# Products of ones ahead of TensorE's waits in an attention and mixture-of-experts layer

## The edit

Products of a 128x128 bf16 matrix of ones with itself are written, and never read, into PSUM: 30 into bank 2 ahead of the waits for the values before the first step; 20 into the bank that the next scores will use, ahead of each of the 11 waits for placed maxima; and 3 into that bank ahead of the scores in every other step of tiles 0 to 5 (58 steps). The products ahead of the prelude become a call of the same helper.

```diff
+FILL_START, FILL_SET, FILL_STEP = 30, 20, 3
...
             pe.wait_ge(ones_ready, 1)
-            for n in range(WARM):
-                pe.matmul(ps[:, 5, 0:P], ones_b[:, :], ones_b[:, :], start=True, stop=True)
+
+            def multiply_ones(bank, times):
+
+                for n in range(times):
+                    pe.matmul(ps[:, bank, 0:P], ones_b[:, :], ones_b[:, :], start=True, stop=True)
+
+            multiply_ones(5, WARM)
             pe.wait_ge(consts, 1)
...
                 i, heads = B_UNITS[u]
                 if u >= 2:
                     pe.wait_ge(exped, u - 1)
+                bank = 2 + 2 * (u % 2)
                 if u in SET_FIRST:
                     m = SET_FIRST[u]
+                    multiply_ones(bank, FILL_SET)
                     pe.wait_ge(max_placed[m % 2], 32 * (m // 2 + 1))
-                bank = 2 + 2 * (u % 2)
+                elif i <= PER_CHUNK + 1:
+                    multiply_ones(bank, FILL_STEP)
                 for jt in range(i + 1):
                     for n, h in enumerate(heads):
                         at = 512 * n + jt * P
...
             pe.wait_ge(rest_ready, CHUNKS * BLOCKS)
+            multiply_ones(2, FILL_START)
             pe.wait_ge(v_ready, TILES)
             pe.wait_ge(sums_cleared, 1)
             pe.wait_ge(ones_placed, 32)
```

## The computation

```python
x = L0_attn_x                                    # (1, 1024, 256)
x = x + _L0_attn_ref(_layernorm(x), w_attn, w_proj)
x = x + _L0_ffn_ref(_layernorm(x), norm_w, router_w, w1, w2, sg, su, sd)

def _L0_attn_ref(x, w_attn, w_proj):             # 16 heads of 16
    q, k, v = split(x @ w_attn, 3)
    att = einsum('bhqd,bhkd->bhqk', q, k) / sqrt(16)
    att = softmax(where(causal, att, -inf))
    return einsum('bhqk,bhkd->bhqd', att, v) @ w_proj

def _L0_ffn_ref(x, ...):
    h = rmsnorm(x, norm_w)
    scores = softmax(h @ router_w.T)
    topk_w, topk_ids = top_k(scores, 4)          # weights normalised over the 4
    gu = ragged_dot(h[tok_idx], w1, group_sizes)
    ys = ragged_dot(silu(g) * u, w2, group_sizes)
    routed = sum(ys * topk_w)
    shared = silu(h @ sg) * (h @ su) @ sd
    return x + routed + shared
```

## Where the time went without the edit

| quantity | value |
|---|---|
| median of 3 runs | 390.37 us (386.56 to 390.46) |
| profiled execution: its own time, its span | 390.57 us, 388.6 us |
| TensorE (PE) busy | 327.1 us (84%), 3034 instructions |
| VectorE (DVE) busy | 237.3 us (61%) |
| ScalarE (ACT) busy | 157.9 us (41%) |
| GpSimd (POOL) busy | 166.1 us (43%) |
| mean granted clock of TensorE, share of full | 0.92 |
| the chain that ended last, by engine | PE 60%; DVE 15%; issue 7%; DMA 6%; POOL 5%; ACT 4% |

### One profiled run, no edit

One profiled execution on the slowest core, in us unless ns is written; L12 is line 12 of the kernel. 1 busy time (PEld: TensorE's weight loads), 2 busy tenths in 40 slices (PEclk: granted clock), 3 DMA queues, 4 the chain that ended last, 5 costly groups with the idle time before them and its releaser, 6 DMA issues.

```text
span 388.6 us, 8862 instructions
## 1 busy us (share of the span) xinstructions
PE 327.1 (84%) x3034; PEld 222.8 (57%) x3035; DVE 237.3 (61%) x694; ACT 157.9 (41%) x304; POOL 166.1 (43%) x281
## 2 busy tenths in 40 slices
PE   8589799598988988979989998999999999999200
PEld 7256444344655535646656654588887878878100
DVE  4345578576879878755685416245555555556577
ACT  2353334333555344565676735133433334333000
POOL 5382442314455433523424543215555555555400
PEclk9989959758999999987999999999999999999755
DMA  6383649932544112033101392335455454553393
GB/s 199 104 207 111 170 130 308 227 107 84 189 146 139 38 37 84 30 122 115 40 2 44 123 308 72 108 102 163 147 157 152 138 162 149 149 154 118 94 403 111
DMA packets 41504, 52.85 MB, mean 136 GB/s; under 512 B 4736, under 2 KB 36640, under 8 KB 41472
## 3 DMA queue, kind: packets, MB, share of 16 engines
q1 hardware_dynamic: 32176, 33.77, 30.2%
q0 software_dynamic: 5328, 14.57, 11.1%
q10 hardware_dynamic: 3968, 4.07, 3.4%
HBM read 28.11 MB, written 17.86 MB: 118 GB/s over the span
## 4 chain that ended last, share of the span: by engine, by line
PE 60%; DVE 15%; issue 7%; DMA 6%; POOL 5%; ACT 4%; ACTq 1%; SPq 0%; POOLq 0%; DVEq 0%
PE ps L923 15%; PE ps L934 7%; PE ps L779 7%; PE ps L733 6%; PE ps L760 6%; DVE x_sb L1299 4%; PE ps L901 4%; DVE row_max L1099 3%; PE ps L706 3%; DMA q_stack<-neg_max 3%; PE ps L832 2%; POOL xs_dram L644 2%; PE ps L928 2%; PE ps L807 1%; PE ps L799 1%
## 5 line engine op out<-in xcount | busy, mean ns | idle before, releaser
L1099 DVE TENSOR_REDUCE row_max<-ps 128x1 f32<-128x512 f32 (+3 forms) x152 | 93.8, 656 | 24.9 <-PE ps L736 17.2
L671 POOL DMA_INDIRECT pair_dram<-ys_sb,row_i x63 | 60.4, 959 | 58.8 <-DVE row_i L1260 49.6
L923 PE MATMUL ps<-w_sb,xs_feat 128*128 x252 | 65.9, 384 | 2.6 <-ACT xs_feat L1057 2.6
L733 PE MATMUL ps<-k_stack,q_stack 96*128 96x512 bf16 (+3 forms) x192 | 59.5, 359 | 9.2 <-DVE row_max L1099 8.3
L760 PE MATMUL ps<-q_stack,k_stack 98*128 98x128 bf16 x576 | 52.0, 230 | 7.5 <-DMA q_stack<-neg_max 5.7
L923 PEld LDWEIGHTS ps<-w_sb,xs_feat 128*128 128x128 f32 x252 | 46.6, 190 | 13.3 <-issue 7.5
L760 PEld LDWEIGHTS ps<-q_stack,k_stack 98*128 98x128 bf16 x576 | 38.8, 104 | 20.1 <-issue 15.1
L1051 ACT ACTIVATE silu_sb<-ps 128x128 f32<-128x128 f32 x63 | 17.5, 277 | 64.0 <-PE ps L923 64.0
L644 POOL DMA_INDIRECT xs_dram<-h_tok,slot_i x32 | 32.4, 1013 | 16.9 <-issue 8.5
L1269 DVE COPY act_feat<-ps 128x128 f32<-128x128 f32 x63 | 18.4, 292 | 33.2 <-PE ps L928 33.2
L934 PE MATMUL ps<-w_sb,act_feat 128*128 x126 | 37.8, 382 | 0.0
(11 more groups left out here) (147 smaller groups left out, 470.3 us busy)
## 6 DMA issues: line engine op xcount, KB each, us to landing
w_sb<-in_L_ffn_w SPq DMA_DIRECT2D x8, 1024.0 KB, 6.8
xs_tok<-xs_dram SPq DMA_DIRECT2D x63, 128.5 KB, 2.1
xs_dram<-zeros SPq DMA_DIRECT2D x1, 4112.0 KB, 19.9
gathered<-pair_dram SPq DMA_DIRECT2D x8, 512.0 KB, 6.6
w_sb<-in_L_ffn_w SPq DMA_DIRECT2D x1, 2048.0 KB, 8.4
w_sb<-in_L_ffn_w ACTq DMA_DIRECT2D x1, 2048.0 KB, 10.8
q_stack<-parts SPq DMA_DIRECT2D x12, 128.0 KB, 2.5
k_stack<-parts SPq DMA_DIRECT2D x12, 128.0 KB, 2.6
```

Source lines behind the costliest of these rows:

```text
L671: pool.indirect_dma_start(pair_dram, bass.IndirectOffsetOnAxis(row_i[:, b:b + 1], 0), ys_sb[:, b % RING, :], None).then_inc(ys_stored[b % ...
L733: last = pe.matmul(ps[:, a % 2, n * kw:(n + 1) * kw], query(slice(0, ROWS), i, h), k_stack[0:ROWS, h, k0:k0 + kw], start=True, stop=not di ...
L923: last = pe.matmul(ps[:, n % 2, 0:D], xs_feat[:, r, c, :], w1_sb[:, bass.ds(at + c * EXPERTS * D, D)], start=(c == 0), stop=(c == DC - 1))
L1099: dve.tensor_reduce(row_max[:, part, i, heads[0]:heads[-1] + 1], ps[:, a % 2, 0:len(heads) * kw].rearrange("p (h k) -> p h k", h=len(heads ...
```

## Timing with the edit

Slower: a run takes 0.78% more time than it did.

| quantity | before | changed |
|---|---|---|
| median of 15 runs | 388.55 us (383.85 to 391.63) | 389.56 us (387.38 to 392.12) |
| ratio | 1 | 1.0078, 95% interval 1.0046 to 1.0109 |
| profiled execution: its time, its span | 390.57 us, 388.6 us | 389.72 us, 387.8 us |
| TensorE busy | 327.1 us | 337.3 us |
| mean granted clock of TensorE | 0.92 | 0.96 |

The change brought nothing: the time is level to 0.8% longer. The ratio keeps only executions within 1.5% of each kernel's fastest, which drops seven of the 15 of before and none of the changed kernel; over all executions the medians lie 1.0 us (0.3%) apart.

The account below looks back on a forecast made before the run. TensorE was taken to set the pace up to about 240 us, VectorE close behind. Ones costing 11 us, less some 2 us of slack, against 10 us returned at best nearly closed: 389 us, range 380 to 398.

Parts of the forecast that it names:

- the cost: Ones added to TensorE's work: 8 us for the sets plus 3.3 us in the steps, 11 us, less some 2 us of slack.
- the return: Time coming back at full clock in three slow stretches: 2 us, 3 to 6 us and 2 us, until VectorE limits.
- the sum: Cost of 11 us less some 2 us of slack, against 10 us back at best; said to nearly close.
- 10 us at best: Upper end of what full clock could bring back over the three half-clock stretches between 50 and 178 us.
- the stretch put at 2 us: First half-clock stretch, 50 to 60 us: full clock was to return 2 us of its 10.
- Denser work: Possible extra on top of the return: busier TensorE may also lift some waits for VectorE; no size given.
- A third of the step ones: Steps: 0.17 us added in each, about 9.9 us; a third taken as delay, the rest falling into waits for VectorE and ScalarE.
- The sets were put at 8 us: Eleven sets of 20 ones: only four wait for placed maxima, so at least seven times 1.1 us is added.
- The first 30 ones fit the wait for the values: Ahead of the first step: 30 ones, 1.7 us, free inside TensorE's 1.81 us wait for the values.
- The named danger: At 77 us TensorE still idles after 1.1 us of ones, clock falls, step ones cost 0.32 us each: 398 us.

## Review

### Why the prediction was wrong

**The main cause.** The 424 products of ones gave TensorE its clock back and cost a little more than that was worth. Time at half clock, estimated for each execution as 2 x (1 - granted clock) x span, fell from 60.4 to 29.0 us in the mean. What the ones cost was measured by leaving them out. Without the three ones of each step the kernel took 386.55 us against 389.56 us, at nearly the same clock: 3.0 us saved. Without the sets, the 20 ones ahead of each of the 11 waits for placed maxima, it took 385.39 us: 4.2 us saved, although that kernel has 6.3 us more half clock. Over 41 executions of the kernel before, each us of half clock goes with 0.24 us of time, which puts those 6.3 us at 1.5 us and the sets at 5.7 us. That is 8.7 us paid. Against that, the same 0.24 puts the 31.4 us of half clock removed at an estimated 7.6 us returned.

By the ratios of each kernel to before (0.9967 without the step ones, 0.9946 without the sets, 1.0078 for the change) the savings are 4.3 and 5.1 us, and with the 1.5 us 10.9 us are paid. The change itself measured 1.0 us longer between the medians and 3.0 us by its ratio; taken off the costs, that leaves a return of 7.7 us (8.7 - 1.0) or 7.9 us (10.9 - 3.0), close to the 7.6 us.

**Two sides apart.** With 40 ones for 20 in each set (220 more) the kernel took 401.61 us, 9.7 us over the changed kernel by the ratios and 12.0 us directly, for 12.5 us of products. With six ones for three in each step (174 more) it took 395.16 us, 4.9 or 5.6 us over, for 9.9 us. In both the clock could hardly rise further: that is the cost alone. With ones only at the start and ahead of tiles 1, 2, 6 and 7, 110 in place of 424, the kernel took 383.83 us against 390.45 us of before on the same chip (ratio 0.9827, 0.9755 to 0.9899), with 38.6 us of half clock for 61.8 us: most of the return, with little of the cost.

**The step that failed: the return stood in the sum at its best.** The prediction put the cost at about 9 us and the return at 7 to 10 us (2 at tile 0, 3 to 6 at tile 2, 2 at tile 6), and took the "10 us at best", so that the time came out just below that of before. The runs put the return at some 8 us, as above, and the sign turned. How exact is that? Each ratio has an interval of some 0.3 to 0.4% (1.2 to 1.6 us) to either side, and the 0.24 is carried from the 46 us of half clock that the kernel before has at least down to 29 us; the 28 fastest executions give 0.17, the changed kernel's own 0.37. So it is shown that the change gained nothing, and that the best case of the return wasn't reached by these estimates; how the miss divides between the return and the cost (8.7 to 10.9 us) stays open.

The tiles of the profiled pair show where the return came, with the price of the ones in each tile still in it. Tile 0, which fills most of the stretch put at 2 us, became 0.55 us shorter. Tile 2, put at 3 to 6 us, gave 3.02 us; VectorE was then busy 4.86 of 5 us from 80 us on. Tile 6 gave 2.70 us for the 2 expected. Denser work was to lift some waits for VectorE as well. TensorE's wait for VectorE's row maxima did fall, from 8.3 to 5.2 us, but it is 8.9 us with the step ones left out and the clock still full: the ones fill these waits, and the fuller clock doesn't lift them.

**The cost was sized nearly right.** One product was priced at 0.057 us and took 0.056 us. The spacing agrees with what the Trainium skill states in "TensorE: Matmul & The Clock Gate" (section "Wait — 56ns, not 53.3ns?"): 55 to 56 ns between products of 128 columns at the full clock. A third of the step ones, 3.3 us, was taken as delay, and 3.0 to 4.3 of 9.9 us came. The sets were put at 8 us less some 2 us of slack, and cost an estimated 5.7 to 6.6 us. The first 30 ones fit the wait for the values: with no sets behind them they took 1.85 us, for the 1.81 us that TensorE waited there before.

**The named danger didn't come.** The prediction feared that TensorE would still idle ahead of tile 2, behind the long clearing transfer, and lose the clock there. In the changed kernel the scores of tile 2 follow their 20 ones without a wait (75.69 and 76.80 us), and the clock stays full to 365 us. The danger is real, though: with ones only at the start and ahead of four tiles TensorE still waited 1.78 us there behind its 20 ones, and the clock was at half from 76.3 to 86.5 us.

**The time of before.** The forecast of 389 us is close to the 389.56 us measured, but it was meant as a gain on 390.37 us, the median of three executions that reach from 386.56 to 390.46 us. Fifteen have a median of 388.55 us. In the profiled pair, whose execution of before took 390.57 us, the time does fall by 0.85 us, much as the sum had it; over all executions it doesn't. That the forecast lies so near is therefore in part luck. A gain of 1 us can't be forecast from three executions of a kernel whose times spread over 8 us with its clock.

### What to carry to other kernels

Filler work on TensorE is free only where TensorE truly waits; where the wait has long been met, most of a train is paid, as doubling the ones ahead of the waits showed (9.7 to 12.0 of 12.5 us). Price a clock dip by what the other engines leave to gain in that stretch, not by the time at half clock, and take a return off the middle of its range, not the best end. Then place the filler at the few waits that precede the dips: with 110 ones, at the start and ahead of four tiles, the kernel took 1.7% less than before, where with 424 it took 0.8% more.

### What the hardware showed beyond that

Half clock cost less than half. A rule of the Trainium skill ("TensorE: Matmul & The Clock Gate", section "Terms"), in which K of every N clock pulses reach TensorE, puts the penalty at throttled time x (1 - K/N), 0.5 us for each us here. The executions of before show 0.17 to 0.24 us, those of the changed kernel 0.37 us, and the kernel with 110 ones gained 6.6 us for 23.2 us less half clock (0.28 us, its ones already paid). What fits this, though no run shows it to be the reason: in the dips VectorE stands close behind TensorE (3.98 and 3.89 of 5 us busy). The half clock at the end, where TensorE has no work, costs nothing at all.

The clock fell without a long idle stretch. Ahead of the dip at 49.8 us TensorE was busy 6.57 of 10 us at full clock, and its longest wait for another engine was 1.81 us. It then stayed at half for 10.3 us, in which TensorE was busy 9.87 of the 10 us from 50 to 60 us. The dips also differ between executions of one kernel: the same program took 384.42 to 393.36 us on one chip, at granted clocks from 0.940 down to 0.907, and time and half clock go together at a correlation of 0.88.
